# Expert attention with stationary tokens: two experts' weights stream past each tile of tokens in three passes, and the gates are applied to the rows as they leave the bank

### What does this kernel compute?

```python
logits = normalize(x) @ normalize(sim, 0) - sigmoid(gates)
gated  = relu(logits)                      # an expert is active where this is > 0,
                                           # else the token's two best experts are
gate   = softmax(where(mask > 0, gated, -inf))           # tokens x 16
q, k, v = (sum_e gate[:, e] * (x @ W[e]) for W in (q_proj, k_proj, v_proj))
a      = softmax(causal(q @ k.T / 8)) @ v                # one head of 64
y      = sum_e gate[:, e] * (a @ o_proj[e])
x      = layernorm(x + y)
```

### Which lines change?

`expert_row` and the gate spreading of the projections are gone, as is `xw`. Tokens and the weights of q, k and v are split into a high and a low part in f32r; ACT rounds the weights, POOL makes the low parts. One unit is a tile of tokens (stationary) against two experts (384 moving columns) in three passes: high x high, high x low, low x high. The unit's result is not accumulated over experts in the bank: of a tile's eight units, DVE multiplies four by the gates out of the bank and adds them up (`add_pair`), ACT scales the other four into `scaled_rows` (`scale_pair`), and POOL adds those eight row blocks in three steps (8 to 4 to 2 to 1). Attention on tile g-2 is issued between the units of tile g. The causal bias is added by a bf16 matmul, the division by the softmax's total moves to the end (`finish`), and the mixing of the first sequence is laced with the attention on the last two tiles. The logits no longer wait for the norms, and the gates come in two halves.

```diff
+
+
+def columns(tile, n):
+
...
+        x_high, x_low = sb("x_high", [P, NT, P], F32R), sb("x_low", [P, NT, P], F32R)
+        w_high, w_low = sb("w_high", [P, NE, QKV], F32R), sb("w_low", [P, NE, QKV], F32R)
...
-        NX = 4
-        xw = sb("xw", [P, NX, HT, P])
-        qk_rows = sb("qk_rows", [P, NT, 2 * HD])
+        ident16, bias16 = sb("ident16", [P, P], BF16), sb("bias16", [P, P], BF16)
+        acc = sb("acc", [P, 2, QKV])
+        scaled_rows = sb("scaled_rows", [P, 2, NE // 2, QKV])
...
+        plan = ["xT0", "size", "logit0", "xT1", "logit1"]
         ring = core.ring.plan(plan, range(4, BANKS))
-        held = core.ring.plan(["qkv00", "qkv01", "qkv10", "qkv11", "att0", "att1", "out0", "out1"], range(4))
+        ring.update(core.ring.plan([f"unit{g}_{j}" for g in range(NT) for j in range(PAIRS)], range(4)))
+        plan = []
+        for g in range(NT + 1):
+            plan += [f"att{g - 3}"] if g >= 3 else []
+            plan += [f"s{g - 2}", f"pT{g - 2}"] if g >= 2 else []
+            plan += [f"qkT{g - 1}"] if g >= 1 else []
+        plan += [f"att{NT - 2}", f"s{NT - 1}", f"pT{NT - 1}", f"att{NT - 1}"]
+        ring.update(core.ring.plan(plan, (4, 5, 6)))
+        ring.update(core.ring.plan(["gateT0", "gateT1", "out0"], (7,)))
+        ring.update(core.ring.plan([f"mix{b}_{j}" for b in range(B) for j in range(PAIRS)], (0, 1, 2)))
+        ring.update(core.ring.plan(["out1"], (3,)))
...
+                def project(g, j):
+
+                    u = PAIRS * g + j
+                    s = ring[f"unit{g}_{j}"]
+                    s.claim(pe)
+                    if g == 0:
+                        pe.wait_ge(w_split, (2 * j + 2) * QKV // 512 + (1 if (2 * j + 2) * QKV % 512 else 0))
+                    if j % 2 and u >= 4:
+                        pe.wait_ge(scaled, (u - 4) // 2 + 1)
+                    three_passes(pe, s.ps[:, 0:2 * QKV], (x_high[:, g], x_low[:, g]),
+                                 (w_high[:, 2 * j:2 * j + 2], w_low[:, 2 * j:2 * j + 2]), True, True).then_inc(s.filled, 1)
+
+                def turn_rows(g):
+                    s = ring[f"qkT{g}"]
+                    s.claim(pe)
+                    ring[f"unit{g}_{PAIRS - 2}"].taken(pe)
+                    pe.wait_ge(summed, g + 1)
+                    pe.matmul(s.ps[:, 0:P], acc[:, g % 2, 0:2 * HD], ident[:, :], start=True, stop=False)
+                    pe.matmul(s.ps[:, 0:P], scaled_rows[:, g % 2, 0, 0:2 * HD], ident[:, :], start=False,
+                              stop=True).then_inc(s.filled, 1)
+
+                def score(g):
+                    b, i = g // HT, g % HT
+                    s = ring[f"s{g}"]
+                    s.claim(pe)
+                    pe.wait_ge(q_ready, g + 1)
+                    ring[f"qkT{g}"].taken(pe)
+                    if g == 0:
+                        pe.wait_ge(bias_ready, 2)
+                    pe.matmul(s.ps[:, 0:(i + 1) * P], qT[:, g], kT[:, HT * b:g + 1], start=True, stop=False,
+                              skip_group_check=True)
+                    pe.matmul(s.ps[:, i * P:(i + 1) * P], ident16[:, :], bias16[:, :], start=False, stop=True,
+                              skip_group_check=True).then_inc(s.filled, 1)
+
+                def turn_prob(g):
+                    s = ring[f"pT{g}"]
+                    s.claim(pe)
+                    ring[f"s{g}"].taken(pe)
+                    for j in range(g % HT + 1):
+                        ins = pe.transpose(s.ps[:, j * P:(j + 1) * P], prob[:, g % 2, j * P:(j + 1) * P], ident[:, :])
...
-                    s.claim(pe)
-                    pe.matmul(s.ps[:, :], t["expert_row"][:, e], gateT[:, half(b)], start=True,
-                              stop=True).then_inc(s.filled, 1)
...
-                        s.claim(pe)
-                    for e in range(LEAD):
-                        spread_gate(b, e)
-                    for e in range(NE):
-                        if e + LEAD < NE:
-                            spread_gate(b, e + LEAD)
-                        n = NE * b + e
-                        ring[f"gate{b}_{e}"].taken(pe)
-                        for i in range(HT):
-                            s = qkv[i // 2]
-                            ins = pe.matmul(s.ps[:, i % 2 * 3 * HD:(i % 2 + 1) * 3 * HD], xw[:, n % NX, i],
-                                            t["w_qkv"][:, e], start=(e == 0 and i % 2 == 0), stop=(e == NE - 1),
-                                            skip_group_check=True)
-                            if e == NE - 1 and i % 2:
-                                ins.then_inc(s.filled, 1)
...
+                pe.wait_ge(x_split, 1)
+                for g in range(NT):
+                    if g == HT:
+                        pe.wait_ge(x_split, 2)
+                    project(g, 0)
+                    if g >= 3:
+                        attend(g - 3)
+                    project(g, 1)
+                    project(g, 2)
+                    if g >= 2:
+                        score(g - 2)
+                    for j in (3, 4, 5):
+                        project(g, j)
+                    if g >= 2:
+                        turn_prob(g - 2)
+                    project(g, 6)
+                    if g >= 1:
+                        turn_rows(g - 1)
+                    project(g, 7)
+                    if g >= HT + 1 and g - HT - 1 < B:
+                        turn_gates(g - HT - 1)
+
...
+
+                for b in range(B):
+                    ring[f"gateT{b}"].taken(pe)
+                for j in range(LEAD):
+                    spread_pair(0, j)
+                attend(NT - 3)
+                score(NT - 2)
+                ring["out0"].claim(pe)
+                mix(0, (0, 1))
+                turn_prob(NT - 2)
+                mix(0, (2,))
+                turn_rows(NT - 1)
+                mix(0, (3,))
+                attend(NT - 2)
+                score(NT - 1)
+                mix(0, (4, 5))
+                turn_prob(NT - 1)
+                mix(0, (6, 7))
+                attend(NT - 1)
+                for j in range(LEAD):
+                    spread_pair(1, j)
+                ring["out1"].claim(pe)
+                mix(1, range(PAIRS))
 
             @block.scalar
             def _(act):
                 step = core.steps(act, "act")
-                load_exp_and_log(act)
...
+                def scale_pair(g, j):
+
+                    s = ring[f"unit{g}_{j}"]
                     s.ready(act)
-                    act.copy(gateT[:, half(b)], s.ps[0:3 * NE, :]).then_inc(s.drained, 1)
-                for b in range(B):
                     for n in range(2):
-                        s = held[f"qkv{b}{n}"]
+                        e = 2 * j + n
+                        ins = act.activation(scaled_rows[:, g % 2, j - 1 + n], s.ps[:, n * QKV:(n + 1) * QKV], ACT.Copy,
+                                             scale=gate[:, g, e:e + 1])
+                        ins.then_inc(s.drained if n else scaled, 1)
...
+                def prob_exp(g):
+                    s = ring[f"s{g}"]
+                    act.wait_ge(max_ready, g + 1)
+                    if g >= 2:
+                        ring[f"pT{g - 2}"].ready(act)
+                    cols = (g % HT + 1) * P
+                    act.activation(prob[:, g % 2, 0:cols], s.ps[:, 0:cols], ACT.Exp, bias=top[:, g:g + 1],
+                                   accum_out=total[:, g:g + 1]).then_inc(s.drained, 1)
+
...
+                def round_weights(n):
+                    act.copy(columns(w_high, n), columns(t["w_qkv"], n)).then_inc(w_high_ready, 1)
+
+                core.wait_loaded(act, "ea")
+                round_weights(0)
+                round_weights(1)
+                move_x(0)
+                round_weights(2)
+                move_x(1)
+                act.wait_ge(squares, 3)
+                step(act.activation(size_log[:, :], size[:, :], ACT.Ln, scale=float(2 ** 40)))
+                act.activation(unit[:, :], size_log[:, :], ACT.Exp, scale=-0.5).then_inc(exps, 1)
+                for n in range(3, 6):
+                    round_weights(n)
+                gate_exp(0)
+                for g in range(NT):
+                    if g % HT == 0:
+                        act.wait_ge(gate_ready, g // HT + 1)
+                    if g >= 2:
+                        move_rows(g - 2)
+                        act.wait_ge(v_ready, g - 1)
+                    if g >= 3:
+                        move_attended(g - 3)
+                    scale_pair(g, 1)
+                    if g == 1:
+                        gate_exp(1)
+                    scale_pair(g, 3)
+                    if g >= 2:
+                        prob_exp(g - 2)
+                    scale_pair(g, 5)
+                    scale_pair(g, 7)
+                    if g >= HT + 1 and g - HT - 1 < B:
+                        s = ring[f"gateT{g - HT - 1}"]
                         s.ready(act)
-                        g = HT * b + 2 * n
```

(167 more changed lines are left out.)

257 lines of the change are left out of this document (110 added, 147 removed).

### What did one profiled run look like?

The page is one execution under the profiler, slowest core; times in us unless marked ns, Lnnn a source line. Parts: engine busy times, 40 slices in busy tenths (PEclk is TensorE's granted clock), DMA queues, the critical chain, the costliest instruction groups (busy, mean ns, idle before and its releaser), DMA issues. The chain is left out here.

```text
span 725.4 us, 11429 instructions
## 1 busy us (share of the span) xinstructions
PE 518.1 (71%) x4105; PEld 370.9 (51%) x4105; DVE 434.3 (60%) x1388; ACT 236.7 (33%) x549; POOL 171.4 (24%) x210
## 2 busy tenths in 40 slices
PE   3597535655797259997886667787678869899970
PEld 2265412635685237774465346675537745555540
DVE  4579878989357653322345579888567647123225
ACT  4599411110033110012200373554226603133331
POOL 2123001637120000000000142332046224424440
PEclk9689757697899659995567577799959979999995
DMA  9100033100000300000000000000090400411012
GB/s 274 38 3 2 1 103 130 31 1 1 1 1 0 92 23 0 1 1 0 1 0 1 0 1 1 1 2 2 2 394 6 124 1 28 120 50 33 30 38 87
DMA packets 26180, 29.48 MB, mean 41 GB/s; under 512 B 5129, under 2 KB 21241, under 8 KB 25610
## 3 DMA queue, kind: packets, MB, share of 16 engines
q1 hardware_dynamic: 24188, 25.28, 11.0%
q0 software_dynamic: 1504, 3.15, 1.3%
q10 hardware_dynamic: 432, 0.33, 0.2%
HBM read 22.60 MB, written 6.15 MB: 40 GB/s over the span
## 5 line engine op out<-in xcount | busy, mean ns | idle before, releaser
L1537 PE MATMUL banks<-w_qkv,ea_xw 128*128 128x192 f32 x256 | 49.9, 343 | 0.1
L1537 PEld LDWEIGHTS banks<-w_qkv,ea_xw 128*128 128x128 f32 x256 | 42.0, 194 | 7.0 <-issue 5.5
L3108 DVE TENSOR_TENSOR em_inner<-banks,em_soft 128x256 f32<-128x256 f32 x31 | 13.2, 425 | 52.5 <-ACT em_soft L2944 52.5
L1729 DVE TENSOR_TENSOR ea_xw<-ea_xT,banks 128x512 f32<-128x512 f32 x32 | 21.5, 686 | 34.7 <-PE banks L1520 34.7
L2133 POOL MEMSET ga_ones<- 128x128 f32 x1 | 0.2, 205 | 176.1 <-POOLq L1481 176.1
L2992 POOL DMA_INDIRECT em_results<-em_y_slot,slot_rows x31 | 29.6, 954 | 49.8 <-DVE em_y_slot L3116 48.9
L193 ACT ACTIVATE norm_log<-norm_var 128x4 f32<-128x4 f32 x20 | 4.1, 204 | 108.6 <-DVE norm_var L176 108.6
L2882 PE MATMUL banks<-em_up,em_slotT 128*128 x62 | 34.9, 645 | 0.0
L2149 POOL TENSOR_TENSOR ga_to_end<-ga_cum 128x512 f32<-128x512 f32 x8 | 12.4, 1545 | 65.8 <-DVE ga_cum L2205 65.7
L2944 ACT ACTIVATE em_soft<-banks 128x256 f32<-128x256 f32 x31 | 11.9, 385 | 42.8 <-PE banks L2882 42.8
L1599 PE MATMUL banks<-w_o,ea_mixed 128*128 128x128 f32 x128 | 22.0, 336 | 4.2 <-DVE ea_mixed L1757 4.2
(11 more groups left out here) (491 smaller groups left out, 1455.1 us busy)
## 6 DMA issues: line engine op xcount, KB each, us to landing
em_up<-in_em_up SPq DMA_DIRECT2D x3, 1536.0 KB, 11.1
em_down<-in_em_down SPq DMA_DIRECT2D x3, 768.0 KB, 12.6
em_slots<-slot_rows SPq DMA_DIRECT2D x1, 2108.0 KB, 10.5
w_qkv<-in_w_qkv SPq DMA_DIRECT2D x1, 1536.0 KB, 8.2
slot_rows<-em_slots SPq DMA_DIRECT2D x1, 1360.0 KB, 8.5
cos_lag<-in_cos_lag SPq DMA_DIRECT2D x1, 1024.0 KB, 5.6
sin_lag<-in_sin_lag SPq DMA_DIRECT2D x1, 1024.0 KB, 7.9
cos_half<-in_cos_half SPq DMA_DIRECT2D x1, 1024.0 KB, 10.1
```

The lines of the kernel that those rows point to most:

```text
L1537: ins = pe.matmul(s.ps[:, i % 2 * 3 * HD:(i % 2 + 1) * 3 * HD], xw[:, n % NX, i], t["w_qkv"][:, e], start=(e == 0 and i % 2 == 0), stop=(e ...
L1729: dve.tensor_tensor(xw[:, n % NX], xT[:, half(b)], s.ps[:, :].rearrange("p (i t) -> p i t", i=HT), ALU.mult).then_inc(s.drained, 1)
L3108: dve.tensor_tensor(inner[:, n % NW], s.ps[:, HE:2 * HE], soft[:, n % NW], ALU.mult).then_inc(inner_ready, 1)
```

### How long did it take before?

| what | value |
|---|---|
| time, median of 3 launches (lowest, highest) | 729.02 us (726.95, 730.47) |
| the profiled execution: its time, its span | 727.24 us, 725.4 us |
| mean granted TensorE clock of that execution | 0.818 |
| busy over the whole span: PE, DVE, ACT, POOL | 71%, 60%, 33%, 24% |
| first DVE instruction of the layer (L1663) | 246.6 us |
| first and last projection matmul (L1537) | 267.2 and 324.0 us |
| first and last product with v (L1577) | 329.3 and 361.4 us |
| first and last output projection (L1599) | 363.6 and 393.3 us |
| last write of the layer's output `x` (L182) | starts 397.7 us |
| mixing matmuls, busy: L1599 x128, L1588 x16 | 22.0 us, 6.9 us |

### What happened to the run time?

New time over old: 0.962, so faster.

| | before | after |
|---|---|---|
| median of the launches (lowest, highest) | 727.99 us (726.82, 730.47), 4 runs | 701.26 us (695.70, 704.93), 4 runs |
| the profiled execution: time, span | 727.24, 725.4 us | 697.67, 695.4 us |
| mean granted TensorE clock | 0.818 | 0.835 |
| the layer, first DVE instruction to last write of `x` | 246.6 to 398.0, 151.4 us | 246.9 to 365.5, 118.6 us |

The ratio is 0.962, 95% interval 0.954 to 0.971: 26.7 us less, where 51 less had been forecast. Beside the other experiments the changed kernel ran again, at a ratio of 0.960 (0.955 to 0.966), 29.5 us less. Its eight runs fall into two groups, 695.7 to 698.0 us at granted clocks of 0.825 to 0.837, and 703.8 to 704.9 us at 0.813 to 0.822; both profiled executions are of the first.

The account below looks back on a forecast made before the run. The prediction took projections as bound by TensorE and attention as a chain of short steps with no engine full. Gates 13, loop 52 and tail 35 us make 100 against 151, 51 us less: 678 us, range 660 to 702.

Parts of the forecast that it names:

- The layer's three terms: In the changed layer: gates 13 us, eight tiles 52 us, tail 35 us; sum 100 us against 151.
- Direction and bound of TensorE: Old projections bound by TensorE, busy 57.07 of 57.20 us; attention, 39.7 us, a chain of short steps, no engine full.
- The tail: Last two tiles of attention laced with mixing, then second mixing and norm: 35 us, about what mixing and norm took alone.
- The loop: Projections with attention between them: 6.5 us a tile, 52 us for eight, where both took 97.
- the handoffs between the engines: In the loop, handoffs among TensorE, DVE, ACT and POOL, with TensorE's about 5.5 us, give 6.5 us a tile.
- 192 elements out of a bank: Draining in the loop: a 192-wide row costs DVE and ACT about 0.35 us, eight per tile on each.
- The gates: Start of the layer: 13 us instead of 20.6, with POOL's splitting, some 14 us, mostly beside them.
- Behind the layer: The layers after the changed one were claimed to keep their times.
- The rival: In the projections, f32r passes no faster than f32 take 150 us, near 765 us in all; chance of slower 0.04.

Follow-up runs that it names:

- POOL quiet: Changed kernel with the low parts of tokens and weights left out, zero-filled by POOL at the layer's start: 690.04 us, ratio 0.950 to the kernel before.

### Why the kernel got faster, and by half of what was forecast

**The cause of the gain.** The layer went from 151.4 to 118.6 us, because the projections and most of the attention, two stages of 57.1 and 39.3 us one after the other, became one loop of 59.8 us. The gates gave 5.0 us, this merging 36.6, and the last stage, which took in two tiles of attention, cost 8.8. The part that one edit isolates is the overlap: with the attention of six tiles put behind the projections and all else kept, the layer took 132.0 us and the kernel 712.3 us instead of 697.3. So the overlap is worth 13 to 15 us, less than half of the layer's gain. The other 19.4 us are there without it, and are read from the lengths of the stages in that run and not isolated: 5.0 us in the gates (15.6 for 20.6), 7.4 in the projections (49.7 for 57.1, although they hold three passes, their draining and the stops below), and 7.0 in attention, mixing and norm together (66.7 for 73.7). The form of the passes gave little: one f32 matmul per unit made the layer 3.1 us longer, and the kernel, at 700.1 us, is not clear of the spread. That the spreads of the gates and the multiplication of tokens are gone, and that each tile's weights move 384 columns wide, was not tried alone.

**The size: half, and each stage short.** The time of 701.3 us lies at the upper end of the range of 660 to 702, not near the 678 named. The layer's three terms were all too short, by 2.6 us (gates), 7.8 (loop) and 8.2 (tail), and the next layer, taken as unchanged, was 2.4 us longer.

**Direction and bound of TensorE: right.** The prediction read the old projections as full of TensorE work (57.0 us busy of 57.1) and the old attention as a chain of waits at half clock (29.8 us busy of 39.3, clock 0.55). Put alone again, six tiles of attention ran at a clock of 0.57, with TensorE busy for 16.6 us of 20.7. A pass of 384 columns was taken at 0.16 us as the likely case; it measured 0.17 us.

**The tail: the largest miss, 8 us.** The prediction gave the last two tiles of attention, both mixings and the norm 35 us, "about what mixing and norm took alone", 34.4 us. It measured 43.2. TensorE is busy for 32.2 us of it, and mixing and norm alone had been 25.8 in the kernel before: the laced attention is TensorE work of its own, and lacing can hide waits but no work. With the lacing undone the tail was 46.8 us, so it hides 3.6 us. (The kernel then took 707.7 us, 7 to 10 more; in the trace 5.5 us of that lie in the last two layers and 1.6 in the loop, where the code is the same, so they are not the lacing's.) And six microseconds behind the loop (325 to 331 us) went at a clock of 0.54.

**The loop: 7.8 us over the 52 forecast.** The prediction made it 6.5 us a tile from TensorE's work and the handoffs between the engines. The handoffs were counted, two stops of TensorE were not. In the second tile DVE computes the second sequence's gates and TensorE idles for 2.7 us; in the fourth it splits the gates for mixing, where a cast of 384 elements takes 1.93 us behind an addition of POOL, and TensorE idles for 2.9 us. In the run whose units were one f32 matmul each, the cast began just before POOL's addition and took 0.36 us, and TensorE idled for 1.05 us; by that comparison most of this stop is a collision with POOL, like the one in the gates below. Beside them stand 8 us at half clock, behind the wait for the gates and behind the first stop, worth some 3 us (21 passes at a pitch of 0.32 instead of 0.17). The rate itself was near: the five tiles without such a stop took 6.6, 6.7, 8.0, 7.1 and 6.9 us, 2.8 us more in sum than at 6.5. One term in it was small by a fifth: 192 elements out of a bank cost 0.42 us on DVE and on ACT, where 0.35 had been scaled from wider rows. ScalarE's rows behind that scaling had immediate operands, while a gate is one value per partition. The Trainium skill, page "ScalarE: Activation LUTs", section "What ACT_TABLE_LOAD costs", adds some 93 ns for such an operand; by its figures 192 elements would take an estimated 439 ns, and the trace has 420.

**What bounds a tile: two limits close together.** With attention put behind the projections a tile took 5.9 us, and TensorE waited 1.0 us of it for POOL's third addition. With one pass instead of three, which takes 22 us of work off TensorE, the loop took 52.4 us, some 7 us less, the late tiles 1.4 us less each, and the kernel 692.4 us, 5 to 7 less; part of the gain was lost to TensorE's clock, 0.76 against 0.85 in a tail of the same code, which took 3.7 us longer. With f32 matmuls, about 1.2 us more work a tile, the five tiles without a stop took 0.5 us more each. So neither TensorE nor the handoffs alone set the pace.

**The gates: 15.6 us where 13 had been forecast.** The prediction put POOL's splitting "mostly beside them" at no cost. It costs 5.7 us there: small DVE operations with two inputs in SBUF waited for POOL's subtractions, three of 24 elements with 1.14 to 1.20 us instead of 0.18. With the subtractions left out the gates took 9.9 us and the kernel 690.0 us, 7.3 below the changed one. That this term still came near is luck, two errors against each other: the chain itself was shorter than thought, and the collision was not seen.

**Behind the layer.** The prediction let the later layers keep their times. The next one took 2.4 us more, at a lower clock near its start (0.53 against 0.82 in ten of its microseconds). With that the profiled executions differ by 30.0 us (32.8 less 2.4, and small change); the medians differ by 26.7 us in the first series and 29.5 in the second.

**The rival: f32r passes as slow as f32, near 765 us.** It did not come: nine f32r passes in a row started 0.17 us apart, and one f32 matmul of the same width costs an estimated 0.67 us, about four passes. Its 765 us do not follow from its own terms either: 150 us for the passes in place of the 52 of the loop make 198 us for the layer, 47 more than before, so near 775.

### What carries over to other kernels?

Work laced into a stage that another engine fills is free only for its waits: add its own busy time on the full engine to the sum. Before a helper engine is given work "beside" a chain of small VectorE operations, see which of them read two inputs from SBUF; here 5.7 us of small steps came from POOL work that nobody waited for, and one cast with a single SBUF input was held too. And look at stops of TensorE twice, once for the idle time and once for the half clock that can stand behind them: it cost some 3 us here, behind two of three stops, beside 12 us of idling (6.7, 2.7 and 2.9).

### What did the runs show of the hardware?

- A DVE operation of 24 elements with two SBUF inputs took 1.14 to 1.20 us beside POOL's subtractions of 1.25 us and 0.18 us without them. Row additions that read a bank and one SBUF tile were not held: 410 to 420 ns in all 56.
- DVE's cast of 128x384 from bf16 to f32 in SBUF took 1.93 us when it began 0.1 us after POOL's addition of 768, and 0.36 us when it began 0.04 us before it (in the run whose units were one f32 matmul each); that addition and the next then took 3.06 us together instead of 2.87.
- An f32r pass of 128x128 against 384 columns starts every 0.17 us at full clock and every 0.32 us at half.
- The granted clock was at 0.50 behind 6.7 us and behind 2.7 us of TensorE's idling, but in the same execution stayed at 1.00 through 2.9 us of idling near 290 us. With POOL quiet, and again with the lacing undone, the stop at the same place in the code was followed by 0.50 for some 6 us, and that tile took 12.7 us instead of 10.2.
- Equal code took different time by its clock elsewhere too: the last two layers 5.5 us more, at 0.78 and 0.87 instead of 0.83 and 0.90, in the execution with the lacing undone. No run of the changed kernel near 704 us was profiled, so where its 7 us against the shorter runs lie is not shown.
- POOL's addition of 768 f32 took 1,825 ns, 384 took 1,002 and 192 took 597.
